# Value products of two pairs at a visit, and small VectorE operations recast, in a differential-attention and mixture-of-experts block

## The edit

The value products are visited four times a batch, for two pairs each, in steps 1, 5, 9 and 13. `probs` becomes a ring of three pairs, whose third slot lies in the buffer of the down weights; the half of these weights that would lie there is loaded after the last value products. The transposes of the maxima move from step 3 to step 1, those of the normalised outputs and the output projection one step back. On VectorE the first part of the maxima is rounded to bf16 by a reduction over an axis of one element instead of a copy, and the comparison of the router reads the indices as unsigned integers, without a copy to fp32. The squares of the outputs move from GpSimd to ScalarE.

```diff
-ROUTE_TOP, ROUTE_BOTH, ROUTE_CARRY, ROUTE_ROWS, ROUTE_STEPS = 3, 8, 12, 16, 16
+PAIR_RING = 3
+LATE_PARTS = 2
+LATE_WD = (WEIGHT_PARTS - LATE_PARTS) * NE * FF // WEIGHT_PARTS
+ROUTE_TOP, ROUTE_BOTH, ROUTE_CARRY, ROUTE_ROWS, ROUTE_STEPS = 3, 7, 11, 15, 15
...
-        MISC1 = [(ont_ready, 1, -2), (attn_scaled, 1, -2), (nmt_ready, 2, 0), (on2_ready, 3, -1),
+        MISC1 = [(nmt_ready, 2, 0), (ont_ready, 1, -2), (attn_scaled, 1, -2), (on2_ready, 3, -1),
                  (h2t_ready, 1, -3), (route, 1, -3), (nmt_ready, 1, 1), (route, ROUTE_CARRY, -3),
                  (on2_ready, 2, 0)]
 
...
+        pair_slots = (probs[:, 0], probs[:, 1],
+                      wd[:, LATE_WD:LATE_WD + 3 * BANK].rearrange("p (k c) -> p k c", k=3))
+
+        def pair_slot(b, g):
+            return pair_slots[(b.n * PAIRS + g) % PAIR_RING]
...
-            def outputs(b, g):
-
-                if g == 0:
+            def outputs(b, q):
+
+                if q == 0:
                     wait(pe, v_ready, b)
-                wait(pe, masked, b, 3 * (g + 1))
-                if g % 2 == 0:
-
-                    wait(pe, ot_ready, b, g // 2) if g else wait(pe, ot_ready, b.plus(-1))
-                for tile in range(NT):
-                    n = SEQ if tile == 0 else P
-                    for j in range(4):
-                        src = (probs[:, g % 2, j // 2, (j % 2) * SEQ:(j % 2 + 1) * SEQ] if tile == 0
-                               else probs[:, g % 2, 2, j * P:(j + 1) * P])
-                        m = nc.tensor.matmul(p_out[32 * j:32 * j + 32, g % 2, SEQ - n:SEQ],
-                                             v[:, b.par, tile, 2 * g + j // 2, :], src,
-                                             start=(tile == 0), stop=(tile == 1))
-                m.then_inc(pv_done.sem, 1)
+                wait(pe, masked, b, 6 * (q + 1))
+                wait(pe, ot_ready, b, q) if q else wait(pe, ot_ready, b.plus(-1))
+                for g in (2 * q, 2 * q + 1):
+                    held = pair_slot(b, g)
+                    for tile in range(NT):
+                        n = SEQ if tile == 0 else P
+                        for j in range(4):
+                            src = (held[:, j // 2, (j % 2) * SEQ:(j % 2 + 1) * SEQ] if tile == 0
+                                   else held[:, 2, j * P:(j + 1) * P])
+                            m = nc.tensor.matmul(p_out[32 * j:32 * j + 32, g % 2, SEQ - n:SEQ],
+                                                 v[:, b.par, tile, 2 * g + j // 2, :], src,
+                                                 start=(tile == 0), stop=(tile == 1))
+                    m.then_inc(pv_done.sem, 1)
...
-                    if s % 2:
-                        g = s // 2 - 1
-                        if g >= 0 and active(b2):
-                            outputs(b2, g)
-                        if g < 0 and active(bC):
-                            outputs(bC, g + PAIRS)
+                    if s % 4 == 1:
+                        q = s // 4 - 1
+                        if q >= 0 and active(b2):
+                            outputs(b2, q)
+                        if q < 0 and active(bC):
+                            outputs(bC, PAIRS // 2 - 1)
+                    if s == 1 and active(b2):
+                        max_to_rows(i, b2, 1, 0)
                     if s == 0 and active(bA):
                         mix_free(pe, i, 0, 0)
                         wait(pe, xn_ready, bA)
                         for tile in range(NT):
                             m = nc.tensor.transpose(p_mix[:, 0, tile * P:(tile + 1) * P], xn[:, tile, :], idf[:])
                         m.then_inc(xt_ps.sem, 1)
-                    if s == 1 and active(bW):
-                        mix_free(pe, i, 1, 0)
+                    if s == 2 and active(bW):
...
-                    if s == 2 and active(bW):
-                        mix_free(pe, i, 1, 1)
+                    if s == 3 and active(bW):
+                        mix_free(pe, i, 1, 2)
...
-                    if s == 3 and active(b2):
-                        max_to_rows(i, b2, 1, 2)
...
-                if k == 0:
-                    wait(act, pv_done, b, g - 1) if g >= 2 else wait(act, pv_done, b.plus(-1), PAIRS - 1 + g)
-                nc.scalar.activation(probs[:, g % 2, k, :], p_exp[:, k, :], ACT.Exp, scale=SCALE).then_inc(exp_done.sem, 1)
+                if k == 0 and b.n * PAIRS + g >= PAIR_RING:
+
+                    act.wait_ge(pv_done.sem, b.n * PAIRS + g - PAIR_RING + 1)
+                nc.scalar.activation(pair_slot(b, g)[:, k, :], p_exp[:, k, :], ACT.Exp, scale=SCALE).then_inc(exp_done.sem, 1)
...
-                if 0 <= i.c - 2 < 3 * WEIGHT_PARTS:
+                if 0 <= i.c - 2 < 3 * WEIGHT_PARTS - LATE_PARTS:
 
                     w, part = divmod(i.c - 2, WEIGHT_PARTS)
                     at = slice(part * NE * FF // WEIGHT_PARTS, (part + 1) * NE * FF // WEIGHT_PARTS)
                     act.dma_start((w_all[:, 0, at], w_all[:, 1, at], wd[:, at])[w],
                                   (gate_w, up_w, down_w)[w][:, at]).then_inc(ffn_w_loaded, 16)
+                if i.c == NB + 1:
+
+                    act.wait_ge(pv_done.sem, PAIRS * NB)
+                    for part in range(WEIGHT_PARTS - LATE_PARTS, WEIGHT_PARTS):
+                        at = slice(part * NE * FF // WEIGHT_PARTS, (part + 1) * NE * FF // WEIGHT_PARTS)
+                        act.dma_start(wd[:, at], down_w[:, at]).then_inc(ffn_w_loaded, 16)
...
-                    if s == 1 and active(bW):
-                        wait(act, ont_ps, bW)
-                        nc.scalar.copy(ont[:].rearrange("p a k -> p (a k)"), p_mix[:, 1, :]).then_inc(ont_ready.sem, 1)
+                    if s == 1 and active(b2):
+                        copy_max(b2, 1)
                     if s in (6, 10, 14) and active(b2):
                         copy_outputs(b2, (s - 6) // 4)
                     if s == 2 and active(bC):
                         copy_outputs(bC, 3)
+                    if s == 2 and active(bW):
+                        wait(act, ont_ps, bW)
+                        nc.scalar.copy(ont[:].rearrange("p a k -> p (a k)"), p_mix[:, 1, :]).then_inc(ont_ready.sem, 1)
                     if s == 1 and active(bA):
                         high_part(bA, 0)
                     if s == 3 and active(bA):
                         middle_part(bA, 0)
-                    if s == 3 and active(b2):
-                        copy_max(b2, 1)
...
+                    if s == 9 and active(bC):
+                        wait(act, o_ready, bC)
+                        wait(act, rms_sum, bC.plus(-1))
+                        nc.scalar.activation(osq[:], o[:], ACT.Square).then_inc(osq_ready.sem, 1)
...
-                    ins = V.tensor_copy(nm[:, w, :, 0, :], src)
+                    ins = V.reduce_max(nm[:, w, :, 0, :], src.unsqueeze(3), AX.X)
...
-                    if s < 2 and active(b2):
-                        minus_max(b2, 1, s)
+                    if s == 0 and active(b2):
+                        minus_max(b2, 1, 0)
                     if s == 0 and active(bW):
 
                         dve.wait_ge(newton, NEWTON * (i.n + LEAD - 1) - 1)
@@ -1316,9 +1335,11 @@
                         V.tensor_tensor(on_tok[:].rearrange("p t (h d) -> p (t h) d", d=2 * DH), o[:],
                                         rstd[:, 0:NT * NH].unsqueeze(2).to_broadcast([P, NT * NH, 2 * DH]),
                                         ALU.mult).then_inc(on_ready.sem, 1)
+                    if s == 0 and active(b2):
+                        minus_max(b2, 1, 1)
...
-                    if s == 3 and active(bW):
+                    if s == 4 and active(bW):
...
-                    if s == 6 and active(bW):
+                    if s == 7 and active(bW):
...
-                    if s == 7 and active(bW):
+                    if s == 9 and active(bW):
...
-                            V.tensor_copy(topf[:].rearrange("p j t -> p t j"), top8i[:, :, 0:2]).then_inc(route.sem, 1)
-                            wait(dve, route, bR, 6)
-                            V.tensor_tensor(chosen[:], iota8[:].unsqueeze(1).to_broadcast([P, 2 * NT, NE]),
-                                            topf[:].rearrange("p j t -> p (j t)").unsqueeze(2).to_broadcast([P, 2 * NT, NE]),
+                            V.tensor_tensor(chosen[:].rearrange("p (j t) e -> p j t e", j=2),
+                                            iota8[:].unsqueeze(1).unsqueeze(1).to_broadcast([P, 2, NT, NE]),
+                                            top8i[:, :, 0:2].rearrange("p t j -> p j t").unsqueeze(3).to_broadcast([P, 2, NT, NE]),
                                             ALU.is_equal).then_inc(route.sem, 1)
...
-                blocks = (probs[:, g % 2, k, :].rearrange("p (t k) -> p t k", t=2)[:, :, 0:P] if k < 2
-                          else probs[:, g % 2, k, :].rearrange("p (t k) -> p t k", t=4))
+                bank = pair_slot(b, g)[:, k, :]
```

(32 more changed lines are left out.)

## What the kernel has to compute

```python
# x: [32, 256, 128]; 16 heads, dh = 8; 8 experts, top 2
h = layernorm(x) * (1 + ca) + sa
A1 = where(causal, Q1 @ K1.T * scaling, -inf); A2 = where(causal, Q2 @ K2.T * scaling, -inf)
attn = softmax(A1) - lam * softmax(A2)
O = attn @ V
O = O / sqrt(mean(O * O) + EPS) * rms_scale * (1 - LAMBDA_INIT)
x = x + ga * (O @ W_o.T)
h = layernorm(x) * (1 + cb) + sb
logits = h @ router_w.T + router_b
topv, topi = top_k(logits, 2); gates = softmax(topv)
x = x + gb * sum over e of (gates * (topi == e)) * (silu(h @ gate_w[e].T) * (h @ up_w[e].T)) @ down_w[e].T
```

## The kernel as it stood

| what | before |
|---|---|
| time, median of 3 | 1466.34 us (1466.12 to 1468.69) |
| span of the profiled execution | 1467.2 us |
| TensorE busy (matmuls) | 1319.9 us, 90% |
| VectorE busy | 1132.3 us, 77% |
| ScalarE busy | 954.1 us, 65% |
| GpSimd busy | 876.0 us, 60% |
| 300 to 900 us: TensorE, VectorE, ScalarE, GpSimd busy | 573.3, 517.8, 458.2, 432.0 us |
| ScalarE's wait for scores, 300 to 900 us | 98.0 us |
| VectorE's wait for scores, 300 to 900 us | 76.5 us |

### Its profile

One profiled execution on the slowest core, in us unless ns is written; L12 is line 12 of the kernel. 1 busy time (PEld: TensorE's weight loads), 2 busy tenths in 40 slices (PEclk: granted clock), 3 DMA queues, 4 the chain that ended last, 5 costly groups with the idle time before them and its releaser, 6 DMA issues.

```text
span 1467.2 us, 41229 instructions
## 1 busy us (share of the span) xinstructions
PE 1319.9 (90%) x13680; PEld 1076.2 (73%) x13807; DVE 1132.3 (77%) x2853; ACT 954.1 (65%) x2002; POOL 876.0 (60%) x1285
## 2 busy tenths in 40 slices
PE   2799999999999999999999999997379999999983
PEld 1577777777777777777777777764279999999973
DVE  4878888888888888888888888884466666666646
ACT  2377777777777777777777777765245555555540
POOL 3255777677776767777676777767423434343436
PEclk9999999999999999999999999998589999999995
DMA  4444445454454634434344443423511212121219
GB/s 109 116 122 130 134 116 143 125 143 128 130 138 124 148 97 121 124 106 122 96 127 117 108 121 103 114 65 68 92 52 51 56 50 55 47 57 49 56 37 331
DMA packets 168871, 155.10 MB, mean 106 GB/s; under 512 B 20420, under 2 KB 146122, under 8 KB 168693
## 3 DMA queue, kind: packets, MB, share of 16 engines
q1 hardware_dynamic: 148072, 124.53, 32.8%
q0 software_dynamic: 8640, 16.93, 3.8%
q10 hardware_dynamic: 11984, 11.42, 2.8%
HBM read 87.64 MB, written 66.07 MB: 105 GB/s over the span
## 4 chain that ended last, share of the span: by engine, by line
PE 69%; DVE 16%; issue 8%; DMA 3%; POOL 2%; SPq 1%; ACT 1%; DVEq 0%; POOLq 0%; ACTq 0%
PE p_out L864 9%; PE p_mix L518 9%; PE p_exp L488 7%; PE p_max L488 7%; PE p_max L813 6%; PE p_exp L841 5%; PE p_mix L880 4%; DVE mx L1212 4%; PE p_exp L847 4%; PE p_mix L874 4%; PE p_max L821 3%; PE p_max L815 3%; DVE mx L1215 2%; PE p_mix L937 2%; DVE topf L1372 1%
## 5 line engine op out<-in xcount | busy, mean ns | idle before, releaser
L1015 ACT ACTIVATE probs<-p_exp 128x512 f32<-128x512 f32 x768 | 447.8, 603 | 159.9 <-PE p_exp L841 143.0
L1445 POOL TENSOR_SCALAR_AFFINE_SELECT probs<-probs 128x256 f32<-128x256 f32 (+1 forms) x768 | 366.0, 486 | 265.5 <-ACT probs L1015 253.0
L1212 DVE TENSOR_REDUCE mx<-p_max 128x2 f32<-128x512 f32 x512 | 351.1, 687 | 128.6 <-PE p_max L815 127.6
L665 POOL DMA_INDIRECT pair_out<-probs,v x142 | 140.4, 989 | 219.8 <-ACT probs L562 196.1
L813 PE MATMUL p_max<-kt,qt 96*128 96x256 bf16 x1024 | 198.1, 275 | 44.9 <-DVE mx L1212 25.3
L864 PE MATMUL p_out<-probs,v 128*32 128x256 f32 (+1 forms) x4096 | 221.7, 334 | 14.4 <-POOL probs L1445 8.3
L841 PE MATMUL p_exp<-qt,kt 100*128 100x256 bf16 x1024 | 196.0, 273 | 0.0
L864 PEld LDWEIGHTS p_out<-probs,v 128*32 128x32 f32 x4096 | 112.7, 110 | 85.8 <-POOL probs L1445 24.4
L1215 DVE TENSOR_REDUCE mx<-p_max 128x4 f32<-128x512 f32 x256 | 173.0, 676 | 0.4 <-PE p_max L824 0.3
L1455 POOL DMA_INDIRECT rows_sorted<-h,idx x128 | 134.7, 1053 | 40.1 <-issue 19.6
L813 PEld LDWEIGHTS p_max<-kt,qt 96*128 96x128 bf16 x1024 | 87.7, 100 | 91.2 <-DVE mx L1212 25.5
(11 more groups left out here) (168 smaller groups left out, 2775.7 us busy)
## 6 DMA issues: line engine op xcount, KB each, us to landing
qt<-q_parts SPq DMA_DIRECT2D x64, 384.0 KB
q_parts<-part_h SPq DMA_DIRECT2D x96, 128.0 KB, 2.0
kt<-k_parts SPq DMA_DIRECT2D x128, 96.0 KB
v<-rows_sorted SPq DMA_DIRECT2D x71, 130.0 KB, 2.2
q_parts<-part_m SPq DMA_DIRECT2D x64, 128.0 KB, 2.0
kt<-k_parts SPq DMA_DIRECT2D x128, 64.0 KB
kt<-pair_out SPq DMA_DIRECT2D x16, 512.0 KB, 9.0
mods<-mod_rows SPq DMA_DIRECT2D x32, 192.0 KB
```

The source lines that it names most:

```text
L665: nc.gpsimd.indirect_dma_start(pair_out, bass.IndirectOffsetOnAxis(rows_in[:, j.slot, t, DIM:DIM + 1].bitcast(U32), 0), rows_out[:, j.slot ...
L1015: nc.scalar.activation(probs[:, g % 2, k, :], p_exp[:, k, :], ACT.Exp, scale=SCALE).then_inc(exp_done.sem, 1)
L1212: m = V.reduce_max(mx[:, w, 1, :, h8:h8 + 1].rearrange("p t o -> p (t o)"), p_max[:, bank, :].rearrange("p (t k) -> p t k", t=2), AX.X, ne ...
L1445: G.affine_select(out=blocks, in_=blocks, compare_op=ALU.is_ge, fill=zero, base=0, pattern=[[0, 2 if k < 2 else 4], [1, P]], channel_multi ...
```

## Timing with the edit

The kernel now needs 2.3% more time.

The changed kernel took 1500.56 us, median of 4 (1499.81 to 1503.37), against 1466.37 us for the kernel before (median of 4 here, of 3 above): 34.2 us more, ratio 1.0231 with a 95% interval of 1.0215 to 1.0247. The forecast was 1442 us.

What follows compares the result with a forecast made beforehand. The prediction took TensorE to set the pace in the attention stage, VectorE holding it up now and then. From 1466 us it took 16 and 15 and added 6, giving 1441; it forecast 1442 us, range 1421 to 1467.

Steps and rivals of the forecast that it cites:

- The step that failed: Attention: the earlier turn of the maxima's transposes and late load of half the down weights should be hidden; nothing charged.
- Entries and exits of the visits: TensorE's value products: four visits fewer worth at most 0.96 us a batch; half counted, 0.5 us, 16 us in all.
- The price of the long visits: Attention: engines without new scores during longer visits, plus ScalarE's square of about 0.6 us; charged 0.2 us a batch, 6 us.
- the bursts: Double-length visits leave VectorE and ScalarE without new scores for 0.8 us more; within the 0.2 us a batch charged.
- VectorE's term: Maxima and router: casts dropped or made reductions save VectorE 1.5 us a batch; half of TensorE's waits counted, 15 us.
- The way to the other side: Scores outpace VectorE's reductions, TensorE waits 0.6 us more a batch than it saves: 1485 us; slower was given 0.14.

## Looking back

### Why the prediction was wrong

**Main cause.** The kernel became slower through one instruction's place in VectorE's program. The change put the output projection one step later, and the scaling of its result behind the row maximum of step 4, while the transposes that need the same `p_mix` bank stayed in step 4. TensorE waited 0.90 us for it in every batch, with VectorE idle for 2 us shortly before. With the scaling alone moved to the end of step 3, the changed kernel took 1465.67 us instead of 1500.56 us; and the new order of the `p_mix` products alone, in the kernel before, made that 2.2% slower (1499.63 us). This is shown from both sides. It is not the whole distance to the forecast: without this wait the change would still have gained nothing (1465.67 us against 1465.58 us), as TensorE's waits, 0.83 us a batch before, were still 1.71 us, which took back all that the visits saved.

**The step that failed.** The prediction put the moved transposes and projection at nothing: "The earlier turn of the maxima's transposes and the late load of half the down weights should be hidden", and of the projection's later turn it did not speak. It did not ask whether the readers of the moved products still stood in time before the next user of the bank. That could be seen beforehand: the new position of the scaling, step 4 instead of 3, is in the diff, and VectorE starts every step with a maximum, for whose scores it already waited 76.5 us of 600 before. In place of nothing, the moved order cost 34 us.

**Entries and exits of the visits.** Every visit to the value products was said to cost TensorE some time on the way in and out; four fewer were forecast at up to 0.96 us a batch and counted as 0.5 us. The timeline after shows 0.23 us a dropped visit, 0.92 us a batch; the account of all kernels, 0.6 to 0.9 us. The mechanism was right and the half that was counted was somewhat small.

**The price of the long visits.** The prediction charged them 0.2 us a batch, for VectorE and ScalarE running out of scores during a visit and for a square more on ScalarE. The long visits alone, in the kernel before, cost 19 us (1489.45 against 1470.28 us), though they save TensorE some 20 us of work; beside the small operations they cost 31 us (1471.56 against 1440.60 us). The term was too small, and a second one was missing. Too small was that of the bursts: TensorE's waits for the row maxima rose by 0.3 us a batch in the first comparison and by 0.6 us in the second. Missing, and larger, were the round trips, in which a product goes to `p_mix`, another engine copies it and a later matmul reads the copy. In the kernel before, value products lay between many a copy by ScalarE and the matmul that reads it, as in step 7 between the router's transposes and its logits, and the copy ran unseen behind them. With the visits in steps 1, 5, 9 and 13 alone, TensorE reached the logits 0.33 us, the input's transposes 0.43 us and the maxima's transposes 0.32 us before the copy or the scaling was through. Where ScalarE's copies of the value products were moved behind those that TensorE waits for (on top of the scaling in step 3), the time fell from 1465.7 to 1442.3 us. That this is the forecast's number is chance: the saving on VectorE was larger than forecast, and so was the price of the visits.

**VectorE's term.** The small operations (a reduction instead of a cast of the maxima, no cast of the router's indices, the squares on ScalarE) were forecast at 15 us and measured at 25 us, alone in the kernel before (1440.60 us). The direction and the place were right, as TensorE's wait for the maxima fell from 16.5 to 3.7 us in 600 us; the size was not. The prediction took the saving for 1.5 us of VectorE's time a batch and half of the waits; it was about 1.0 us of time and four fifths of the waits. The 0.5 us between went to neighbours: `on_tok` 678 to 936 ns, `both` 160 to 360 ns.

**The way to the other side** was named as scores that come in bursts faster than VectorE reduces them, so that TensorE waits 0.6 us more a batch than it saves, for 1485 us. TensorE's waits for VectorE's maxima did grow with the long visits, but alone they do not turn the result: the 0.3 to 0.6 us a batch is no more than what the visits save, and in the slower kernel the wait before those scores was shorter than in the kernel before (12.8 against 18.6 us in 600 us), as the small operations shorten it too. What made the kernel slower is another thing, so that the time came near is luck.

**Small readings.** A batch took 30.35 us, not 30.0, TensorE ended the attention at 1072.6 us, not at 990, and the sum gave 1441 us where the forecast says 1442. None of this bears on the outcome.

**What stays open.** The three parts alone, small operations, new order and long visits, come to -1.7, +2.2 and +1.4%, 1.9% together, against 2.3% measured: they do not quite add. Near the end the kernel after took 15.5 us between the products that count the router's choices (L983, before L975) in two of the last batches where the one before took 12.4 us, with the late loads of the down weights (8.5 us each) under way. With the scaling moved it was 11.7 us though the loads were still late. The trace after puts most of it at one wait: the scaling of that batch stood idle for 6.57 us until the DMA of its modulation rows (`mods`) had landed, against 4.32 us before, and TensorE behind it for 3.01 against 0.75 us. Whether the late loads delayed that DMA no run shows.

### What to carry to other kernels

When work on a shared buffer moves in one engine's program, follow it to its reader and on to the buffer's next user: in a fixed program order the reader must stand ahead of any instruction that waits for something the first engine makes later. A block of matmuls that stands between the two ends of a round trip hides the time of the copy: before such blocks are gathered in fewer places, list the round trips that they cover. Compare with and without a part in more than one setting: the long visits cost 19 us in one kernel and 31 us in another. And take the waits of the bounding engine per batch from the trace: here they rose from 0.8 to 2.6 us, while its busy share fell from 90% to 87%.

### What the runs showed of the hardware

**A small VectorE instruction can last until the GpSimd instruction beside it ends.** Timeline of all engines before, the same cast of four elements twice, in the loop and near the end of the attention:

```profile
527.87 1.04 POOL L1494 TENSOR_TENSOR osq<-o 128x512 f32<-128x512 f32 x1
...
528.27 0.66 DVE L1372 CAST topf<-top8i 128x4 f32<-128x4 uint32 x1
...
1057.43 0.96 POOL L1455 DMA_INDIRECT rows_sorted<-h,idx  x1 [0.30 <-issue]
...
1058.34 0.17 DVE L1372 CAST topf<-top8i 128x4 f32<-128x4 uint32 x1
```

The first ends at 528.93, with GpSimd's product (528.91), after 0.66 us; the second, for which GpSimd is busy only up to 1058.39, its first 0.05 us, takes 0.17 us. The same in the kernel after:

```profile
512.43 1.28 POOL L1511 TENSOR_TENSOR o<-on 128x512 f32<-128x512 f32 x1
512.48 0.18 DVE L1244 TENSOR_REDUCE nm<-mx 128x32 bf16<-128x32 f32 x1
...
512.87 0.90 DVE L1247 TENSOR_TENSOR nm<-mx,nm 128x32 bf16<-128x32 f32 x1
```

The reduction runs at once, 0.18 us, although GpSimd is busy; the subtraction behind it, two tensors in SBUF, ends at 513.77, just behind GpSimd's sum (513.71). So a reduction over an axis of one element did here the work of a cast without the wait (176 ns in the mean of 38), but an instruction of the other kind behind it takes over the wait if GpSimd is still at work. That it is the GpSimd instruction that holds it is inferred from the equal ends; no run took GpSimd's work away by itself. The Trainium skill agrees: "Advanced Engine Details and Errata", section VectorE Performance Modes, says that VectorE's second SBUF port is shared with GpSimd and that instructions using it block one another, and its table marks a cast as having a two-port mode and `tensor_reduce` as having none; "GPSIMD Engine Reference", Key points, adds instructions with two SBUF inputs, like this subtraction.

**A visit of value products costs more than its columns**, 0.23 us here for entry and exit. Before, a visit held TensorE for 0.79 us when products with 128 columns of weights followed, fp32 or bf16, but for 0.67 us when the transposes of the maxima followed, which have 32 columns like the value products (516.73 to 517.40 us in the trace before). The Trainium skill's "TensorEngine Tiling (Array Packing)", Key Properties, says that a change of the tiling mode drains TensorE, and each visit here changes from 128 to 32 columns and back; whether that is the whole of the 0.23 us no run here shows.
